# Two embedding tables held in on-chip memory by columns and copied a sample at a time, in a recommender kernel

**Profile.** The page is one execution under the profiler, slowest core; times in us unless marked ns, Lnnn a source line. Parts: engine busy times, 40 slices in busy tenths (PEclk is TensorE's granted clock), DMA queues, the critical chain, the costliest instruction groups (busy, mean ns, idle before and its releaser), DMA issues.

```text
span 510.6 us, 16008 instructions
## 1 busy us (share of the span) xinstructions
PE 439.0 (86%) x5778; PEld 327.1 (64%) x5778; DVE 234.7 (46%) x587; ACT 123.2 (24%) x230; POOL 374.0 (73%) x400
## 2 busy tenths in 40 slices
PE   4579793798989999998989896998789987799966
PEld 2467672477766767686757775686566856567644
DVE  6976252353444526353545343453525525354234
ACT  3002230123322313223312331223213222123221
POOL 6777777777777777777777777777777777777760
PEclk9799997999999999999999999999989999999989
DMA  9984333343434343433334343333433334343330
GB/s 209 247 160 63 53 78 53 56 75 54 75 52 74 54 64 65 73 53 54 73 54 74 54 75 52 75 54 52 74 57 72 54 53 73 54 74 54 74 52 21
DMA packets 23325, 36.83 MB, mean 72 GB/s; under 512 B 11824, under 2 KB 13744, under 8 KB 23183
## 3 DMA queue, kind: packets, MB, share of 16 engines
q0 software_dynamic: 12544, 25.72, 33.7%
q1 hardware_dynamic: 5492, 4.84, 4.2%
q10 hardware_dynamic: 5276, 6.13, 3.8%
HBM read 32.45 MB, written 4.19 MB: 72 GB/s over the span
## 4 chain that ended last, share of the span: by engine, by line
POOL 73%; issue 23%; PE 2%; DMA 1%; POOLq 0%; ACT 0%; DVE 0%; DVEq 0%
POOL rows L256 73%; DMA rows<-in_L_rec_emb_tables_dram,row_idx 1%; PE out_ps L355 1%; PE gram_ps L337 0%; DMA raw_idx<-in_r_emb_indices_dram 0%; PE hot_ps L282 0%; POOLq L80 0%; PE out_ps L342 0%; PE trans_ps L325 0%; ACT out_sb L453 0%; ACT vecT L425 0%; PE pair_ps L350 0%; PE gram_ps L350 0%; DVE row_idx L481 0%; DVE table_plus L477 0%
## 5 line engine op out<-in xcount | busy, mean ns | idle before, releaser
L256 POOL DMA_INDIRECT rows<-in_L_rec_emb_tables_dram,row_idx x392 | 373.1, 952 | 121.3 <-issue 119.2
L282 PE MATMUL hot_ps<-hot,hot_table 125*128 125x256 f32 x850 | 216.6, 394 | 9.1 <-DVE hot L510 9.0
L282 PEld LDWEIGHTS hot_ps<-hot,hot_table 125*128 125x128 f32 x850 | 158.0, 196 | 49.0 <-issue 27.1
L510 DVE TENSOR_SCALAR hot<-hot_row,cut_row 125x256 f32 (+1 forms) x435 | 134.3, 374 | 28.0 <-PE hot_ps L282 27.1
L543 DVE COPY vecT<-trans_ps 128x512 f32<-128x512 f32 (+1 forms) x56 | 59.5, 1062 | 132.8 <-PE trans_ps L325 132.8
L425 ACT ACTIVATE vecT<-trans_ps 128x512 f32<-128x512 f32 (+1 forms) x56 | 60.5, 1079 | 127.5 <-PE trans_ps L325 127.5
L325 PE MATMUL trans_ps<-ident,rows 128*128 128x128 f32 x400 | 64.2, 278 | 23.1 <-DMA rows<-in_L_rec_emb_tables_dram,row_idx 15.4
L337 PE MATMUL gram_ps<-vecT 128*27 128x27 f32 x4096 | 59.5, 194 | 24.0 <-ACT vecT L412 7.6
L325 PEld LDWEIGHTS trans_ps<-ident,rows 128*128 128x128 f32 x400 | 50.2, 142 | 37.8 <-issue 18.4
L337 PEld LDWEIGHTS gram_ps<-vecT 128*27 128x27 f32 x4096 | 48.4, 104 | 38.8 <-issue 21.5
L559 DVE STREAM_TRANSPOSE prod<-gram_ps 128x864 f32<-128x864 f32 x16 | 17.3, 1083 | 74.3 <-PE gram_ps L337 74.3
(11 more groups left out here) (46 smaller groups left out, 113.4 us busy)
## 6 DMA issues: line engine op xcount, KB each, us to landing
rows<-in_L_rec_emb_tables_dram SPq DMA_DIRECT2D x1024, 0.5 KB
rows<-in_L_rec_emb_tables_dram,row_idx POOLq DMA_INDIRECT x392, 2.5
out_dram<-out_sb ACTq DMA_DIRECT2D x16, 256.0 KB, 3.1
hot_table<-in_L_rec_emb_tables_dram SPq DMA_DIRECT2D x5, 560.0 KB
hot_raw<-in_r_emb_indices_dram ACTq DMA_DIRECT2D x1, 1024.0 KB, 9.0
w_sb<-in_L_rec_W_dram ACTq DMA_DIRECT2D x1, 512.0 KB
wp_pair<-in_L_rec_Wp_dram SPq DMA_DIRECT2D x14, 26.0 KB
hot_table<-in_L_rec_emb_tables_dram SPq DMA_DIRECT2D x5, 65.0 KB
```

The costliest lines, as they stand in the source:

```text
L256: pool.indirect_dma_start(out=rows[s][:, n, :], out_offset=None, in_=table_rows, in_offset=bass.IndirectOffsetOnAxis(ap=row_idx[:, n, t:t ...
L282: mm = pe.matmul(hot_ps[:, 0:SLOTS * P], hot_table[:, c, :], hot[0:CUT, c % (RING * SET), :], start=(c == 0), stop=(c == CUTS - 1))
L510: made = dve.tensor_scalar(hot[0:CUT, (q % RING) * SET + k, :], hot_row[0:CUT, bass.ds(i, 1), :, :].rearrange("q i s p -> q (i s p)"), cut ...
```

**Timings so far.**

| what | value |
|---|---|
| median of 3 runs | 512.57 us |
| the profiled execution's own time | 512.45 us |
| its span in the trace | 510.6 us |
| POOL (GpSimd) busy | 374.0 us, 73% |
| PE (TensorE matmul) busy | 439.0 us, 86% |
| DVE (VectorE) busy | 234.7 us, 46% |
| ACT (ScalarE) busy | 123.2 us, 24% |
| granted TensorE clock, mean | 0.977 of full speed |

**Reference program.**

```python
h = relu(dense @ W0 + b0); h = relu(h @ W1 + b1)       # 13 -> 512 -> 256
b_mlp_out = h @ W2 + b2                                 # -> 128
emb = vmap(lambda tbl, idx: tbl[idx])(emb_tables, emb_indices)     # 26 x 2048 x 128
T = concatenate([b_mlp_out[:, None, :], transpose(emb, (1, 0, 2))], axis=1)   # 2048 x 27 x 128
Z = einsum('bnd,bmd->bnm', T, T)
Z_flat = Z[:, *triu_indices(27, k=1)]                   # 351 products of each sample
y = concatenate([b_mlp_out, Z_flat], axis=1) @ Wp + bp  # -> 2048 x 512
```

**Modification.** Tables 24 and 25 are both brought into SBUF before the loop, staged through the memory of `vecT`, transposed by 100 matmuls on TensorE and copied out so that each row of a table is a column of 128 partitions (`columns`). ScalarE then copies table 24's column for each of the 128 samples of a tile into `vecT`, and VectorE table 25's, each by one instruction on a column whose number is read from SBUF into a register. For the first tile these copies stand behind the tile's transposes (`late`); for the others they are spread over the groups, with 48 (ScalarE) and 16 (VectorE) of the next tile's done ahead. The 0/1 matrices and their matmuls are gone. GpSimd gathers 24 tables a tile; table 23 comes by rows of SyncE in every second tile from the fourth on, so that 377 gathers are issued. The seven groups are now 4, 4, 4, 4, 4, 3 and 1 tables.

```diff
-    PICKED = TABLES - 1
-    BY_ROW = PICKED - 2
+    BY_ACT, BY_DVE = TABLES - 2, TABLES - 1
+    GATHERED = TABLES - 2
+    BY_ROW = GATHERED - 2
...
+    AHEAD_ACT, AHEAD_DVE = (28, 20), (16,)
+    STEP_ACT = ((18, 9, 18, 9, 17, 9), (9, 18, 9, 18, 9, 17))
+    STEP_DVE = ((14, 23, 14, 23, 14, 24), (23, 14, 23, 14, 24, 14))
...
+        columns = [sb(f"columns{h}", [P, VOCAB]) for h in range(len(HELD))]
...
+            for k in range(CUT_LOADS):
+                load(0, k)
+            for k in range(CUT_LOADS):
+                sp.wait_ge(stage_turned, min(TURNS, -(-(k + 1) * LOADED // GROUP)))
+                load(1, k)
...
-                for n in [n for k in range(GROUPS) for n in pool_tables(s, k)]:
+                for n in [n for k in range(GROUPS) for n in (group_tables(k) if t < SLOTS else pool_tables(s, k))]:
...
+            for h in range(len(HELD)):
+                for c in range(CUTS):
...
+                    mm = pe.transpose(turn_banks[g % TURN_BANKS][:, place * CUT:(place + 1) * CUT], stage[:, c, :],
+                                      ident[0:CUT, 0:CUT])
...
-                            if k < SETS - AHEAD:
-                                hot_rows(i, (AHEAD + k) * SET, (AHEAD + k + 1) * SET)
...
-                    pe.wait_ge(hot_copied, SLOTS * (i + 1))
+                    pe.wait_ge(picked_act, SLOTS * i + s + 1)
+                    pe.wait_ge(picked_dve, SLOTS * i + s + 1)
...
+            def pick(s, first, picks):
+                for p, column in enumerate(picks):
+                    made = act.activation(vecT[s][:, first + p, 1 + BY_ACT:2 + BY_ACT],
+                                          columns[0][:, bass.ds(column, 1)], ACT.Copy)
+                return made
...
+            def tile(i, s, late):
+                for k in range(GROUPS):
+                    g = GROUPS * s + k
+                    if k < len(STEP_ACT[s]) and not late:
+                        first = sum(AHEAD_ACT) + sum(STEP_ACT[s][:k])
+                        picks = load_picks(i, s, first, STEP_ACT[s][k])
...
+                    if k < len(STEP_ACT[s]) and not late:
+                        made = pick(s, first, picks)
...
+                if late:
+                    for first in range(0, P, LOAD):
+                        made = pick(s, first, load_picks(i, s, first, LOAD))
+                    made.then_inc(picked_act, 1)
+
+                after = (i, 1) if s == 0 else (i + 1, 0)
+                pick_ahead(*after, 0)
+                act.wait_ge(turned, SLOTS * i + s + 2)
...
+            def pick(s, first, picks):
+                for p, column in enumerate(picks):
+                    made = dve.tensor_scalar(vecT[s][:, first + p, 1 + BY_DVE:2 + BY_DVE],
+                                             columns[1][:, bass.ds(column, 1)], one[:, :], None, ALU.mult)
+                return made
```

More of the change, by code:

```diff
@@ L50, in recommender_kernel @@
     ROW_BYTES = 4 * D
-    PICKED = TABLES - 1
-    BY_ROW = PICKED - 2
-    PIECES = [(0, 2), (2, 13), (13, PICKED)]
+    BY_ACT, BY_DVE = TABLES - 2, TABLES - 1
+    GATHERED = TABLES - 2
+    BY_ROW = GATHERED - 2
+    LOCAL = TABLES - BY_ROW
+    PIECES = [(0, 2), (2, 13), (13, TABLES)]
+    AHEAD_ACT, AHEAD_DVE = (28, 20), (16,)
+    STEP_ACT = ((18, 9, 18, 9, 17, 9), (9, 18, 9, 18, 9, 17))
+    STEP_DVE = ((14, 23, 14, 23, 14, 24), (23, 14, 23, 14, 24, 14))
+    for ahead, step in ((AHEAD_ACT, STEP_ACT), (AHEAD_DVE, STEP_DVE)):
+        assert all(sum(ahead) + sum(step[s]) == P for s in range(SLOTS))
     CUT = 125
     CUTS = VOCAB // CUT
[L56 to L61, removed]
+    assert CUT * CUTS == VOCAB
     CUT_LOADS = 5
     LOADED = CUTS // CUT_LOADS
+    TURNS = -(-CUTS // GROUP)
+    HELD = (BY_ACT, BY_DVE)
+    ALL_TURNS = TURNS * len(HELD)
+    TURN_BANKS = 4
     EVEN = CUT // 16 * 16
@@ L73, in group_tables, with group_of, first_of @@
     def group_tables(k):
-        return range(k * GROUP, min(PICKED, (k + 1) * GROUP))
+        return range(k * GROUP, min(GATHERED - 1, (k + 1) * GROUP)) if k < GROUPS - 1 else range(GATHERED - 1, GATHERED)
+    def group_of(n):
+        return n // GROUP if n < GATHERED - 1 else GROUPS - 1
+    def first_of(k):
+        return group_tables(k)[0]
     def pool_tables(s, k):
@@ L93, in recommender_kernel @@
         ident = sb("ident", [P, P])
[L94 to L102, removed]
-        near_start = sb("near_start", [1, STEPS, P], i32)
[L104 to L110, removed]
+        raw_idx = sb("raw_idx", [P, TABLES, TILES], i32)
+        clamped = sb("clamped", [P, TABLES, TILES])
+        table_i = sb("table_i", [P, GATHERED], i32)
+        table = sb("table", [P, GATHERED])
+        table_plus = sb("table_plus", [P, GATHERED, TILES])
+        row_idx = sb("row_idx", [P, GATHERED, TILES], i32)
+        below = sb("below", [P, LOCAL, TILES])
+        local = sb("local", [P, LOCAL, TILES])
+        one = sb("one", [P, 1])
+        near_start = sb("near_start", [1, STEPS, P], i32)
+        column_idx = [sb(f"column_idx{h}", [1, STEPS + 1, SLOTS, P], i32) for h in range(len(HELD))]
+        columns = [sb(f"columns{h}", [P, VOCAB]) for h in range(len(HELD))]
+        column_parts = [columns[h][:, :].rearrange("d (p c) -> d c p", c=CUTS) for h in range(len(HELD))]
         dense_sb = sb("dense_sb", [P, TILES, FEATURES])
@@ L122, in recommender_kernel @@
         wp_pair = sb("wp_pair", [PAIRS + 1, CHUNKS, OUT])
-        rows = [sb(f"rows{s}", [P, PICKED, D]) for s in range(SLOTS)]
-        vecT = [sb(f"vecT{s}", [P, P, N]) for s in range(SLOTS)]
+        rows = [sb(f"rows{s}", [P, GATHERED, D]) for s in range(SLOTS)]
+        vecT_all = sb("vecT", [P, SLOTS, P, N])
+        vecT = [vecT_all[:, s, :, :] for s in range(SLOTS)]
+        stage = vecT_all[:, :, :, :].rearrange("p s b n -> p (s b n)")[0:CUT, 0:CUTS * D]\
+            .rearrange("p (c d) -> p c d", d=D)
         prod = sb("prod", [P, N + HALF, Q])
@@ L135, in recommender_kernel @@
         mlp_ps = ps("mlp_ps", [P, 512])
-        hot_ps = ps("hot_ps", [P, 512])
-        dense_ps = [mlp_ps, hot_ps]
+        spare_ps = ps("spare_ps", [P, 512])
+        dense_ps = [mlp_ps, spare_ps]
+        flat_ps = [trans_ps[k][:, :, :].rearrange("p a b -> p (a b)") for k in range(2)]
+        near_ps = [gram_ps[:, h, :] for h in range(2)]
+        turn_banks = [flat_ps[0], flat_ps[1], pair_ps[:, :], out_ps[:, :]]
         idx_loaded = [sem(f"idx_loaded{k}") for k in range(len(PIECES))]
@@ L153, in recommender_kernel @@
         idx_ready = sem("idx_ready")
[L154 to L164, removed]
+        local_ready = sem("local_ready")
+        one_ready = sem("one_ready")
+        idx_turned = sem("idx_turned")
+        idx_copied = sem("idx_copied")
+        stage_loaded = [[sem(f"stage_loaded{h}_{k}") for k in range(CUT_LOADS)] for h in range(len(HELD))]
+        stage_turned = sem("stage_turned")
+        columns_dve = sem("columns_dve")
+        columns_act = sem("columns_act")
+        picked_dve = sem("picked_dve")
+        picked_act = sem("picked_act")
+        idx_padded = sem("idx_padded")
         near_gathered = sem("near_gathered")
@@ L212, in _, with load @@
                 sp.dma_start(raw_idx[:, first:last, :], idx_columns[:, first:last, :]).then_inc(idx_loaded[k], 16)
-            sp.dma_start(near_raw, indices[BY_ROW:BY_ROW + 1, :]).then_inc(near_loaded, 16)
-            for k in range(CUT_LOADS):
+            def load(h, k):
                 cuts = slice(k * LOADED, (k + 1) * LOADED)
                 for a, b in ((0, EVEN), (EVEN, CUT)):
-                    sp.dma_start(hot_table[a:b, cuts, :],
-                                 tables[PICKED, :, :].rearrange("(p c) d -> p c d", c=CUTS)[a:b, cuts, :])\
-                        .then_inc(table_loaded[k], 16)
+                    sp.dma_start(stage[a:b, cuts, :],
+                                 tables[HELD[h], :, :].rearrange("(p c) d -> p c d", c=CUTS)[a:b, cuts, :])\
+                        .then_inc(stage_loaded[h][k], 16)
+            for k in range(CUT_LOADS):
[3 more added lines that the diff above has]
+                load(1, k)
             sp.dma_start(wp_mlp[:, :], wp[0:D, :]).then_inc(wp_loaded, 16)
@@ L225, in _ @@
                              wp[first:first + count, :]).then_inc(wp_loaded, 16)
-            with sp.Fori(0, STEPS) as i:
-                sp.wait_ge(near_step, 4)
-                sp.wait_ge(near_free, i + 1)
+            sp.sem_inc(near_gathered, 16)
+            sp.wait_ge(idx_copied, 2)
+            with sp.Fori(1, STEPS) as i:
+                sp.wait_ge(near_free, i)
                 for first in range(0, P, LOAD):
@@ L258, in _ @@
                         in_offset=bass.IndirectOffsetOnAxis(ap=row_idx[:, n, t:t + 1], axis=0),
-                    ).then_inc(gathered[s][n // GROUP], 16)
+                    ).then_inc(gathered[s][group_of(n)], 16)
         @block.tensor
@@ L263, in _ @@
             pe.wait_ge(ident_ready, 1)
-            pe.wait_ge(dense_loaded, 16)
```

(213 more changed lines are left out.)

131 lines of the change are left out of this document (6 added, 125 removed).

**Predicted.** GpSimd was taken to bound the kernel, its gathers and the issue time between them 96% of the chain. 512.6 us less 19.8 us for gathers and tail, plus 8 us for the start, gave about 501 us, range 490 to 532 us.

**Outcome.** The kernel now needs 54.5% more time.

The changed kernel took 792.54 us (median of 4 runs, 791.59 to 794.29) where the kernel before took 512.86 us beside it: a ratio of 1.545, 95% interval 1.541 to 1.549. The profiled span is 791.1 us at a mean granted TensorE clock of 0.654 (before: 510.6 us at 0.977).

A forecast was written before the change was run, and what follows sets the result against it.

The forecast's parts named there:

- The bound: Whole kernel: GpSimd's gathers and the issue time between them are 96% of the chain; removing TensorE's 0/1 products alone gains nothing.
- The gain: GpSimd's gathers: 15 fewer at 1.256 us each save 18.8 us.
- 0.10 to 0.17 us a copy, register work included: One-column copies on ScalarE and VectorE, 128 a tile on each: estimated price of one copy; ScalarE's 13 to 22 us fit.
- The way to a slower kernel: ScalarE's copies: at 0.20 us each, ScalarE takes 33 us a tile, above GpSimd's 29.5, ending near 567 us.
- The start: Before the loop and first tiles: tables turned near 50 us; first tile's copies, 13 to 20 us, stall gathers 6 to 10 us once.
- The end: Last tile's tail: it loses some matmuls, which saves about 1 us more.

**Why the prediction was wrong.**

**The main cause.** The column numbers are read from SBUF into registers, a batch at a time, on the same engines that make the copies, and that cost VectorE more than the gathers saved GpSimd. With the reads taken out of the loop and every copy kept, the kernel took 518.9 us instead of 792.5. The size of the cost comes from where batches begin: with the batches cut so that each begins at a multiple of 4 it took 624.8 us, and VectorE's reads sum to 141.6 us instead of 327.4. VectorE's idle time for which the profile shows no wait ("issue"), ahead of its one-column copies and of its copies of transposed rows, sums to 183.1 + 133.4 = 316.5 us after, to 70.9 + 48.9 = 119.8 us with such batches, and to 0.2 + 5.3 = 5.5 us without reads. Some 18.5 us of the 316.5 are another thing, stops at the jump of the loop (last section).

**The bound: right.** The prediction said that GpSimd bounds the kernel before and that taking the 0/1 products from TensorE gives nothing by itself. The page before bears out the first: GpSimd and its issue are 96% of the chain. The second no run tests by itself; matmuls given back to the changed kernel as idle work gave 803.9 us, but there VectorE set the pace.

**The gain: right in mechanism.** It counted 15 gathers of 1.256 us as 18.8 us. They still come 1.25 us apart. Without reads in the loop the last gather ended at 482.61 + 0.95 = 483.6 us, 12.3 us before the 495.9 us of the kernel before, with 8.9 us lost in waits. That gain shows only when VectorE keeps up, and then the tail takes it back (below).

**The step that failed: "0.10 to 0.17 us a copy, register work included".** The copy alone fits it, at 0.10 us on ScalarE and 0.125 us on VectorE. The read doesn't: over all batches VectorE's reads take 327.4 / 2,064 = 0.159 us a value, and where a batch doesn't begin at a multiple of 4, 14 values take 3.17 us, 0.226 us each. Together that is 0.159 + 0.125 = 0.28 us a copy, and (259.9 busy + 316.5 idle) / 2,064 copies makes 0.28 us too. The estimate was taken from SyncE's row DMAs, 0.33 us apart, which were said to read a register each. But that row of 13 DMAs holds no read: SyncE's read of 32 values stands ahead of it in the trace of the kernel before.

```profile
L232 SPq TENSOR_LOAD <-near_start x1: 2042/2042/2042, 255.8 to 255.8; - x1
```

This read, 2.042 / 32 = 0.064 us a value, was the row to cost register work from. Its batches begin at multiples of 32, though, and most of the new ones don't begin even at a multiple of 4. The Trainium skill (Runtime: NRT & Kernel Launch, Instruction fetch mechanics) has a note that a register load takes about 200 ns a register even in bulk, and the page's Terms speak of loads from HBM. The slow batches here, 0.226 us a value from SBUF, come near it; SyncE's 0.064 us doesn't, and there the measurement decides.

**The way to a slower kernel: named, but on the other engine and too small.** The prediction feared 0.20 us a copy on ScalarE, and 567 us. ScalarE's price was 0.23 us (274.0 us of reads for 2,096 values, and 0.10 us a copy), but VectorE's was 0.28 us. By that figure VectorE's copies and reads take 128 x 0.28 = 36 us a tile, above GpSimd's 29.5 before the (57.2 + 17.3 + 9.3 + 4.7) / 16 = 5.5 us of its other work is counted; a step of two tiles took 92.3 us, as the starts of the same copy in two steps show:

```profile
331.52 1.17 DVE L615 COPY vecT<-trans_ps 128x512 f32<-128x512 f32 x1 [5.05 <-issue]
...
423.81 1.16 DVE L615 COPY vecT<-trans_ps 128x512 f32<-128x512 f32 x1 [4.87 <-issue]
```

**The start: mechanism right, size off.** The tables were transposed by 45 us, as forecast near 50. The first tile's copies then held the fourth tile's gathers back, a stall put at 6 to 10 us; it took 26.7 us, as the wait of GpSimd shows. Those copies were put at 13 to 20 us and took 25 us with their reads: begun at 63 us, they let the first tile's products start only at 88.5 us. The second tile's transposes then waited for the slow reads of its own batches (VectorE stood for 4.22 us ahead of one of them). Without reads in the loop the same wait was 5.69 us, the second line, and with a later one 8.9 us, so the reads are what the estimate lacked:

```profile
119.93 0.94 POOL L275 DMA_INDIRECT rows<-in_L_rec_emb_tables_dram,row_idx  x1 [26.69 <-PE trans_ps L359]
...
99.26 0.95 POOL L275 DMA_INDIRECT rows<-in_L_rec_emb_tables_dram,row_idx  x1 [5.69 <-PE trans_ps L359]
```

**The end: wrong sign.** About 1 us was to be won in the last tile's tail, the time from the last gather to the end. Even without reads in the loop the tail grew from 510.6 - 495.9 = 14.7 us to 513.7 - 483.6 = 30.1 us. VectorE still had its batches to copy between the last groups, and the products waited for them, as two rows of that run show; they also ran longer, 3.01 us against 2.33 before, at a mean granted clock of 0.77 over the tail against 0.96:

```profile
499.95 3.70 DVE L603 TENSOR_SCALAR vecT<-columns,one 128x1 f32 x30
...
502.01 3.01 PE L372 MATMUL gram_ps<-vecT 128*27 128x27 f32 x256 [4.84 <-DVE vecT L603]
```

So even with the reads out of the loop, the change still ended 1.0% above the kernel before (interval 0.7 to 1.3%).

**What to carry to other kernels.**

A register that addresses an instruction has two prices, the instruction and the read of the register, and here VectorE paid both one after the other; look for a row of the read itself before costing a data-dependent copy, and check that the row you scale from holds it. Cut batches of such reads so that each begins at a multiple of four values: here that alone was worth 168 of 792 us. Moving work off the bounding engine pays only up to the slack of the engines that take it on, counted with what stands between their instructions, and in the last tile without any slack at all.

**What the runs showed of the hardware that was not expected.**

- A read of values from SBUF into registers took 0.22 us for each value where the batch began at a sample that is no multiple of 4 (14 values in 3.17 us, 24 values in 5.36 us), and about that for every four values where it did (32 values in 2.04 us on SyncE, 24 values in 1.62 us on VectorE; 14 values, no multiple of 4 themselves, in 1.33 us from sample 76). ScalarE shows the same: 18 values took 1.48 us from sample 84 and 3.87 us from sample 57. That the cause is a wider access to four aligned values is argued from these times, not shown.
- One-column copies overlap: each lasts 0.19 to 0.20 us by its row, but they start 0.10 us (ScalarE) and 0.125 us (VectorE) apart.
- At the jump back to the start of the loop, VectorE and its queue stood still for 2.7 to 3.4 us in the changed kernel, six times, here for 3.16 us:

```profile
418.80 3.16 issue
421.96 0.09 DVEq L640
```

It was 2.7 to 3.5 us with the batches cut at multiples of 4, 0.24 to 0.29 us without reads in the loop, 0.11 to 0.13 us with most copies left out, and 0.07 us in the kernel before. One queue moved the instruction stream in 127 packets in the first two, in 77 and 49 in the runs with a shorter loop body, and in 7 before. So a fetch of a loop body that has grown is the likely reason; no run isolated it. The Trainium skill (Runtime: NRT & Kernel Launch, Instruction fetch mechanics) says that a taken branch to a target outside the engine's instruction window makes a fetch that execution waits for; the 3.16 us here would agree with that.

- TensorE's granted clock, as a mean over the span, was 0.977 in the kernel before, 0.654 in the changed kernel and 0.799 with the idle matmuls given back. Its levels are 1.2 and 2.4 GHz: in the changed kernel it fell to the lower one at about 29 us, at the end of a wait of TensorE of 3.56 us for a table's transfer, and the stretch from 40 to 60 us had 0.51.
